# Expert 2 of a routed mixture on its chosen 1024 tokens, with its token order computed earlier

## The edit

Expert 2 joins the packed experts. Its rows are scaled in blocks 19 to 23 and scattered at once. The places are computed from the ranks in block 19 instead of block 21, ahead of the special tokens' ranks, which move to blocks 21 to 24. Each chunk's transposing transfers wait for the scatters of the first 5, 8 or 9 tiles (`NEEDS`) instead of all nine. Two sets of semaphores are shared by experts of one parity. Expert 2's sums are evicted by ScalarE and gathered, where VectorE added them to `OUT`. GpSimd scales expert 7's tokens before the gathers of expert 4 instead of after them.

```diff
 LEAN = 2
-PACKED = range(RAW + 1, NEXP - 1)
+PACKED = range(RAW, NEXP - 1)
 PTILES = CAP // P
 PART = (0, 3, 6, PTILES)
+NEEDS = (0, 5, 8, TILES)
 OUT_PIECES = ((0, 3), (3, 5), (5, 7), (7, 9))
...
+            if e == RAW - 1:
+                return RAW, {7: (0, 1, 2), 8: (3, 4), 9: (5,), 10: (6,), 11: (7, 8)}.get(i, ())
             first = {0: (0, 1), 1: (2, 3), 2: (4, 5), 3: (6, 7), 4: (8,)}
             if e == RAW and 5 <= i <= 9:
                 return e + 2, first[i - 5]
-            return (e + 1 if e == RAW else e + 2), first.get(i, ()) if e + 2 in PACKED else ()
+            return (e + 1 if e == RAW else e + 2), first.get(i, ()) if RAW <= e and e + 2 in PACKED else ()
+        def rows_packed(e, c):
+            k = packed_before(e)
+            return packed_out[k % 2][c], 16 * (NEEDS[c + 1] - NEEDS[c]) * (k // 2 + 1)
...
                 first = {8: [(1, 0), (1, 1)], 9: [(1, 2), (1, 3)]}
-                second = {2: [(0, 4), (0, 5)], 10: [(1, 0), (1, 1)], 11: [(1, 2), (1, 3)]}
-                return (second if e else first).get(i, [])
-            if (e, i) == (RAW, 0):
-                return [(0, 4), (0, 5)]
+                return ({2: [(0, 4), (0, 5)]} if e else first).get(i, [])
             return [(1, i - 4)] if e == NEXP - 2 and 4 <= i <= 9 else []
...
                 sp.dma_start(routed[e][CAP:T, :], evicted[:, PTILES - 1, :]).then_inc(zeros_out, 16)
-            sp.wait_ge(rows_ready, 1)
-            sp.dma_start(score_rows.rearrange("e (s n) -> s e n", n=P), rows[0:TILES * NEXP, 1, :]
-                         ).then_inc(rows_out, 16)
-            sp.wait_ge(rows_out, 64)
             def load_scores(e, par):
-                if e > RAW:
-                    sp.wait_ge(xs_ready, NCH)
+                sp.wait_ge(rows_ready, 1)
+                sp.dma_start(score_rows.rearrange("e (s n) -> s e n", n=P), rows[0:TILES * NEXP, 1, :]
+                             ).then_inc(rows_out, 16)
+                sp.wait_ge(rows_out, 64)
+                sp.wait_ge(xs_ready, NCH)
                 sp.dma_start(sB[:, par, NSP:], score_rows[e:e + 1, :].to_broadcast([P, T])).then_inc(sB_in[par], 16)
                 sp.dma_start(sB[:, par, 0:NSP], raw_rows_sp[e:e + 1, :].to_broadcast([P, NSP])
                              ).then_inc(sB_in[par], 16)
             def load_packed(e, par):
-                sp.wait_ge(packed_out[e], 16 * TILES)
                 sp.wait_ge(u_mm, (e - 1) * NCH * HK)
                 for c in range(NCH):
+                    sp.wait_ge(*rows_packed(e, c))
                     a, b = PART[c] * P, PART[c + 1] * P
                     off = NSP if c == 0 else 0
...
-            load_scores(2, 0)
+                             ).then_inc(sums_stored(e)[0], 16)
+            load_weights(3, 1)
+            load_packed(2, 0)
             load_scores(NEXP - 1, 1)
-            load_weights(3, 1)
-            load_weights(4, 0)
...
-            def next_tokens(e, par):
-                if e == RAW:
-                    pool.wait_ge(xs_hi, e * (NCH * EK))
-                    pool.wait_ge(xs_lo, token_halves(e * (NCH * EK)))
-                else:
-                    pool.wait_ge(packed_out[e - 1], 16 * TILES)
-                pool.wait_ge(sB_in[par], 32 if e == RAW else 48)
+            def all_packed(e):
+                for c in range(NCH):
+                    pool.wait_ge(*rows_packed(e, c))
+            def last_tokens(e, par):
+                all_packed(PACKED[-2])
+                pool.wait_ge(sB_in[par], 48)
...
                     pool.wait_ge(row_lo, TILES * packed_before(e) + s + 1)
                     pool.indirect_dma_start(packed_rows[e], bass.IndirectOffsetOnAxis(place[:, s, e:e + 1], 0),
-                                            row_buffer(e)[:, s, :], None).then_inc(packed_out[e], 16)
+                                            row_buffer(e)[:, s, :], None
+                                            ).then_inc(rows_packed(e, sum(s >= n for n in NEEDS[1:]))[0], 16)
...
             def gather_sums(e):
-                pool.wait_ge(routed_out[e], 16 * NCH)
+                pool.wait_ge(*sums_stored(e))
                 if e == PACKED[0]:
                     pool.wait_ge(zeros_out, 16 * len(PACKED))
-                    pool.wait_ge(sums_read, RAW * (TILES + 1) + TILES)
...
             ins.then_inc(sp_tie_ready, 1)
-            pool.wait_ge(sm_ready, 1)
+            special_tokens(2, 0)
+            pool.wait_ge(rank_read, 1)
             steps.then(G.tensor_tensor(stay, keep[:], base.unsqueeze(2).to_broadcast([P, TILES, NEXP]), ALU.mult))
             G.tensor_tensor(stay, base.unsqueeze(2).to_broadcast([P, TILES, NEXP]), stay, ALU.subtract
                             ).then_inc(stay_ready, 1)
-            G.tensor_scalar(SMX, SM[:], SXS, 0.0, ALU.mult, ALU.add).then_inc(smx_ready, 1)
-            next_tokens(2, 0)
+            G.tensor_tensor(SM[:], SC[:, 1:], keep[:], ALU.mult).then_inc(sm_ready, 1)
             pool.wait_ge(place_ready, 1)
+            scatter_rows(RAW, range(TILES))
             for e in range(RAW, NEXP):
...
                     scatter_rows(e + 2, range(TILES))
+                if e == NEXP - 3:
+                    last_tokens(NEXP - 1, 1)
                 if e - 1 in PACKED:
                     gather_sums(e - 1)
-                if e == NEXP - 3:
-                    next_tokens(NEXP - 1, 1)
...
                     tokens_hi(1 - par if ahead else par, piece)
-                if e >= RAW:
+                if e:
                     to, pieces = row_pieces(e, i)
...
                     A.activation(wh[:, 1 - par, half], wst[:, 1 - par, half], ACT.Copy, scale=SW).then_inc(ew_hi, 1)
-                if n == 19:
+                if n == 22:
...
                                 allow[:, 1:], ALU.is_lt).then_inc(rank_read, 1)
-                for t in range(2):
-                    steps.did(V.tensor_tensor(allow_sp[:, t], allow[:, 0],
-                                              k16[:, K_SPSEL + t:K_SPSEL + t + 1].to_broadcast([P, NEXP]), ALU.mult))
                 dve.wait_ge(rank_read, 1)
                 for e in range(RAW):
                     steps.did(V.tensor_scalar(keep_s[:, e], keep[:, :, e], 1.0 / (ST_ * SW), None, ALU.mult))
-                V.tensor_tensor(SM[:], SC[:, 1:], keep[:], ALU.mult).then_inc(sm_ready, 1)
+            def scaled_scores():
+                V.scalar_tensor_tensor(out=SMX, in0=SC[:, 1:], scalar=SXS, in1=keep[:], op0=ALU.mult, op1=ALU.mult
+                                       ).then_inc(smx_ready, 1)
+            def special_room():
+                for t in range(2):
+                    ins = V.tensor_tensor(allow_sp[:, t], allow[:, 0],
+                                          k16[:, K_SPSEL + t:K_SPSEL + t + 1].to_broadcast([P, NEXP]), ALU.mult)
+                ins.then_inc(room_ready, 1)
...
-                if n == 22:
+                if n == 23:
                     copy_special_ranks()
-                if n == 23:
+                if n == 24:
                     take_specials()
                 if n == (NEXP * NCH - 1) * HK + 1:
                     special_outputs()
             def sums_beside(n):
-                for e, at_ in ((0, {18: (0, 3), 20: (3, 5), 21: (5, 7), 22: (7, 9)}),
-                               (1, {25: (0, 2), 26: (2, 3), 29: (3, 4), 30: (4, 5), 31: (5, 6), 32: (6, 7), 33: (7, 9)}),
-                               (2, {34: (0, 1), 35: (1, 3), 36: (3, 4), 37: (4, 5), 40: (5, 6), 41: (6, 7), 42: (7, 8), 43: (8, 9)})):
+                for e, at_ in ((0, {18: (0, 3), 21: (3, 5), 22: (5, 7), 24: (7, 9)}),
...
                 sums_beside(n)
+                if n == 18:
+                    scaled_scores()
+                if n == 19:
+                    places()
                 for ahead, piece in token_pieces(e, i):
                     dve.wait_ge(xs_hi, scaled_before(e + ahead) * (NCH * EK) + piece + 1)
                     tokens_lo(1 - par if ahead else par, piece)
-                if e >= RAW:
+                if e:
                     to, pieces = row_pieces(e, i)
                     for s in pieces:
                         rows_lo(to, s)
-                if e not in (0, NEXP - 1):
-                    first = e == 1
-                    if i == (8 if first else 6):
-                        dve.wait_ge(ew_hi, 5 if first else 5 + 2 * (e - 1))
-                        if first:
-                            dve.wait_ge(ew_lo, 12)
-                    for piece in ({8: (0,), 9: (1,), 10: (2, 3), 11: (4, 5)}.get(i, ()) if first else
-                                  (i - 6,) if 6 <= i else ()):
-                        weights_lo(1 - par, piece)
+                if e == 1 and i >= 8:
+                    dve.wait_ge(ew_hi, 5)
+                    weights_lo(0, i - 8)
+                if e == 2 and i < 2:
+                    weights_lo(0, 4 + i)
+                if 2 <= e < NEXP - 1 and i >= 6:
+                    dve.wait_ge(ew_hi, 5 + 2 * (e - 1))
```

(82 more changed lines are left out.)

## What the kernel has to compute

```python
def _L0_ffn_ref(x, wg, w1, w3, w2):
    ...
    xt = x.reshape(bz * slen, dim)
    scores = jax.nn.softmax(xt @ wg, axis=-1)
    top_scores, sel = jax.lax.top_k(scores.T, CAPACITY)
    token_idx = sel.reshape(-1)
    routed = xt[token_idx] * top_scores.reshape(-1, 1)
    routed = routed.reshape(NUM_EXPERTS, CAPACITY, dim)
    h = jax.nn.silu(jnp.einsum('ecd,edh->ech', routed, w1)) * jnp.einsum('ecd,edh->ech', routed, w3)
    routed_out = jnp.einsum('ech,ehd->ecd', h, w2).reshape(-1, dim)
    out = jnp.zeros_like(xt).at[token_idx].add(routed_out)
    return out.reshape(bz, slen, dim)
...
    h = h + _L0_ffn_ref(_layernorm(h, axis=-1), L0_ffn_wg, L0_ffn_w1, L0_ffn_w3, L0_ffn_w2)
    return h
```

## The kernel as it stood

| What | Value |
|---|---|
| median of 3 runs (lowest to highest) | 436.02 us (434.39 to 436.93) |
| profiled execution's own time; its span | 434.12 us; 432.3 us |
| busy: TensorE, VectorE, ScalarE, GpSimd | 403.1, 291.4, 204.3, 154.1 us |
| mean granted TensorE clock, 188.8 to 218.0 us | 0.94 |
| mean granted TensorE clock, 218 to 426 us | 1.00 |
| GpSimd's scaling for expert 2 (line 708), from 207.10 us | 6.92 us |
| GpSimd's gathers (line 761), 36 of them | 57.0 us |

### Its profile

One profiled execution on the slowest core, in us unless ns is written; L12 is line 12 of the kernel. 1 busy time (PEld: TensorE's weight loads), 2 busy tenths in 40 slices (PEclk: granted clock), 3 DMA queues, 4 the chain that ended last, 5 costly groups with the idle time before them and its releaser, 6 DMA issues.

```text
span 432.3 us, 7735 instructions
## 1 busy us (share of the span) xinstructions
PE 403.1 (93%) x2889; PEld 284.8 (66%) x2889; DVE 291.4 (67%) x665; ACT 204.3 (47%) x410; POOL 154.1 (36%) x160
## 2 busy tenths in 40 slices
PE   6969999998998898898799999999999998999995
PEld 5856667574585574566367677786786785586764
DVE  4878687986777648976987787646544458654454
ACT  5555654455234634422346635637634542843420
POOL 1262300300222403023617646106383287084282
PEclk9989999998999799999999999999999999999999
DMA  8913000000004006001442839039279163154155
GB/s 269 411 41 147 1 2 2 1 2 0 0 2 161 24 2 213 5 2 62 198 146 98 146 101 291 38 123 256 74 181 225 51 108 61 39 96 75 45 71 149
DMA packets 35954, 42.30 MB, mean 98 GB/s; under 512 B 20126, under 2 KB 29950, under 8 KB 34766
## 3 DMA queue, kind: packets, MB, share of 16 engines
q1 hardware_dynamic: 28974, 32.38, 24.1%
q0 software_dynamic: 6944, 9.44, 11.0%
HBM read 26.86 MB, written 10.76 MB: 87 GB/s over the span
## 4 chain that ended last, share of the span: by engine, by line
PE 60%; DVE 14%; issue 9%; POOL 7%; ACT 5%; DMA 3%; POOLq 0%; DVEq 0%; SPq 0%; ACTq 0%
PE bank L1450 15%; PE bank L1452 14%; PE bank L1451 14%; POOL front L761 6%; PE bank L1629 4%; PE bank L1767 3%; PE bank L1552 3%; DVE stats L1041 2%; DVE front_weights L1240 2%; DMA front<-routed,front 2%; DVE front L1232 2%; PE bank L1721 1%; ACT Y L940 1%; PE bank L1795 1%; DVE front L1033 1%
## 5 line engine op out<-in xcount | busy, mean ns | idle before, releaser
L1232 DVE SCALAR_TENSOR_TENSOR front<-bank,front 128x384 f32<-128x384 f32 (+2 forms) x88 | 46.6, 530 | 71.8 <-PE bank L1452 71.5
L850 ACT ACTIVATE front<-bank 128x384 f32<-128x384 f32 (+2 forms) x96 | 44.6, 465 | 74.4 <-PE bank L1452 64.7
L859 ACT ACTIVATE front_weights<-front 128x384 f16<-128x384 f32 (+2 forms) x88 | 44.4, 504 | 72.3 <-DVE front L1232 72.2
L1450 PE MATMUL bank<-front,wh 128*128 128x386 f16 (+2 forms) x240 | 77.3, 322 | 0.8 <-DVE front L1232 0.8
L1452 PE MATMUL bank<-front,wl 128*128 128x386 f16 (+2 forms) x240 | 77.5, 323 | 0.0
L1451 PE MATMUL bank<-front,wh 128*128 128x386 f16 (+2 forms) x240 | 77.4, 322 | 0.0
L761 POOL DMA_INDIRECT front<-routed,front x36 | 57.0, 1582 | 55.7 <-DMA routed<-front 46.0
L1450 PE MATMUL bank<-wh,front_weights 128*128 128x256 f16 x248 | 67.7, 273 | 1.8 <-DVE front L1139 1.2
L1240 DVE TENSOR_TENSOR front_weights<-front,front_weights 128x384 f16<-128x384 f32 (+2 forms) x88 | 53.4, 607 | 22.8 <-ACT front_weights L859 22.8
L1452 PE MATMUL bank<-wh,front_weights 128*128 128x256 f16 x248 | 67.6, 273 | 0.0
L1451 PE MATMUL bank<-wl,front_weights 128*128 128x256 f16 x248 | 67.6, 273 | 0.0
(11 more groups left out here) (242 smaller groups left out, 798.6 us busy)
## 6 DMA issues: line engine op xcount, KB each, us to landing
wst<-w SPq DMA_DIRECT2D x8, 1024.0 KB, 5.1
wst<-w SPq DMA_DIRECT2D x8, 512.0 KB, 6.6
routed<-front SPq DMA_DIRECT2D x8, 384.0 KB, 2.8
front<-xT SPq DMA_DIRECT2D x4, 576.0 KB, 8.0
wst<-wqkv SPq DMA_DIRECT2D x1, 1536.0 KB, 13.2
front<-xT SPq DMA_DIRECT2D x3, 384.0 KB, 5.4
front<-score_rows SPq DMA_DIRECT2D x2, 576.0 KB, 5.1
routed<-front SPq DMA_DIRECT2D x4, 256.0 KB, 2.6
```

Source lines behind the costliest of these rows:

```text
L850: A.activation(sg[:, m % 2, 0:w], hidden_bank(e, i, 0)[:, 0:w], ACT.Silu, scale=1.0 if is_lean(e, c) else 1.0 / (SXS * SW)).then_inc(silu_ ...
L859: A.activation(Hh[:, (par + c) % 2, m, 0:w], Tt[:, m % 2, 0:w], ACT.Copy).then_inc(h_hi, 1)
L1232: V.scalar_tensor_tensor(out=Tf[:, c, m, 0:w] if is_lean(e, c) else Tt[:, m % 2, 0:w], in0=hidden_bank(e, i, 1)[:, 0:w], scalar=ST_ * SW i ...
L1450: mm(out, ah, bh, start=start and i == 0, stop=False, skip_group_check=free)
```

## Timing with the edit

Faster: a run takes 1.2% less time than it did.

The changed kernel took 429.13 us (428.52 to 429.87, 4 runs), against 435.2 us before (432.73 to 436.93, 4 runs): a ratio of 0.988, with a 95% interval of 0.983 to 0.992. The profiled execution took 426.7 us of span instead of 432.3 us.

A forecast was written before the change was run, and what follows sets the result against it. TensorE was taken to bound the kernel from expert 1 to the end; 3.7 us of products plus 3 us of waits minus 1 us for the rows' path gave about 6 us less: 430 us, range 426.5 to 434.

The forecast's parts named there:

- a sum of about 6 us less: Whole kernel: 3.7 us from products plus 3 us from waits, less 1 us for the rows' new path.
- the half clock after it: Late in expert 1, TensorE's products after its wait for the places ran at half clock, costing up to 1.7 us.
- The products: Expert 2 on TensorE: 48 products narrowed to 256 columns save 2.4 us, twelve dropped save 1.3 us; 3.7 us together.
- The waits in expert 1: Late in expert 1: earlier places and no GpSimd scaling beside VectorE win 3 us of TensorE's waits and half clock.
- the wait of 2.0 us for the places: Late in expert 1, TensorE stands 2.0 us; the change computes the places three products earlier.
- the stretched operations of VectorE: Late in expert 1, VectorE's operations stretched under GpSimd's 6.92 us of scaling, which the change removes.
- The way of the rows to expert 2: Before expert 2's first product: scatters, transfers and landing end about 219.5, TensorE ready near 218; 1 to 1.5 us lost.
- a median landing of 5.2 us: Before expert 2's first product: the transposing transfers take 5.2 us to land, after two issues of 1.5 us each.
- Expert 7's scaling: Moving GpSimd's scaling of expert 7's tokens shifts a stall of some 2 us, no more.
- The nine further gathers: On GpSimd: nine more gathers, about 17 us, fit in its idle time.
- The other side: End of expert 1: VectorE makes rows 8 us later, TensorE waits at expert 2's chunks, half clock: 439 us; slower 0.08.

## Afterwards

### Why the prediction came out near the time, and which of its steps missed

The prediction was 430 us (426.5 to 434), from a sum of about 6 us less; the changed kernel took 429.1 us against 435.2 us. The total held, but one step named the wrong cost, another was too small, and a loss of 0.3 us was not in the sum. More was won from the waits than forecast (4.1 us for 3) and less from the products (3.3 us for 3.7), so the nearness of the total is in part luck. Parts of the gain are read below from traces, counted from one block late in expert 1 on, because the time up to there differs by up to 4.3 us between executions with nearly the same instructions.

**Main cause.** The gain has two halves. Expert 2 has one tile of 128 tokens less to multiply: with that tile put back alone, the kernel came 3.3 us later. And TensorE reaches expert 2 4.1 us earlier, because expert 2's tokens are no longer scaled by GpSimd beside VectorE and the places come before they are needed. In the kernel before, leaving out GpSimd's scaling alone, with all else in its old order, won 3.9 us; moving the places ahead alone won 2.6 us. Each of them shortens the same wait for the places and removes the half clock after it, so the two do not add up. The changed kernel with GpSimd's scaling put back was not run, so how its 4.1 us divide between the two stays open.

**The products, forecast at 3.7 us: right, a little too large.** 3.3 us were measured. The 12 products of the ninth output tile cost the 1.3 us forecast; the 48 narrower ones saved 2.0 us instead of 2.4, as TensorE waits 0.35 us for VectorE's gating once they are shorter.

**The waits in expert 1, forecast at 3 us: the right mechanism, too small.** 4.1 us were won. The prediction named the wait of 2.0 us for the places, the half clock after it (1.6 us in twelve products) and the stretched operations of VectorE, but counted 3 us for the wait and the clock and nothing for VectorE's own pace. A wait of 0.8 us for VectorE's gating at 210.32 us went as well, and a new one of 0.8 us, for the special tokens' room, came; together these make about 3.6 of the 4.1 us. VectorE was the engine that set this stretch: beside GpSimd's 6.92 us of multiplications four of its operations took 4.66 us, and 2.46 us without them. The Trainium skill, "SBUF — State Buffer", section "Who interferes with whom", states that a VectorE instruction with two inputs in SBUF contends with a GpSimd instruction that reads SBUF, and that the order of issue decides which of the two is blocked. On which operations suffer the trace agrees: the subtraction with both inputs there went from 0.55 to 1.22 and 1.34 us, while the sums, whose first input is in PSUM, took 0.87 us for two either way.

**The way of the rows to expert 2, forecast to cost 1 to 1.5 us: the step that failed.** The chain of scaled rows, scatters and transposing transfers was in time. The rows and scatters ran as counted (fifth scatter at 208.86 us, first transfer at 211.28), but the two transfers had landed when TensorE came at 217.53 us, at most 6.3 us after the first was issued; the prediction had added two issues and a median landing of 5.2 us, 8.2 us together. The term it had too large is the landing. With the transfers held back until TensorE had to wait for them, TensorE's first product started 4.9 us after the first of them was issued (221.79 to 226.71 us); from 211.28 us that gives 216.2 us, an estimate, 1.3 us before TensorE came. In its place 0.7 us was lost to VectorE: with two rows, two sums, a weight part and the special tokens' masks it had no gap between the first two blocks of expert 2, and with the masks (0.74 us) moved to a later block the 0.7 us came back. How little room the rows have is shown by waiting for all nine tiles instead of the first five: 438.05 us, slower than before the change.

**Expert 7's scaling, forecast to shift a stall of 2 us: right.** The stall of VectorE (an operation of 0.56 us that takes 5.87 us before and 6.08 us after) moved from expert 6 to expert 5; its cost went from 2.0 to 2.4 us. Without that scaling the changed kernel came 2.4 us earlier. The 0.3 us of difference was not in the sum.

**The nine further gathers, forecast at about 17 us in GpSimd's idle time: right.** They took 15 us (57.0 to 72.2 us), and up to the last block the traces leave no more than 0.2 us of loss that they could have made. After TensorE's last product the changed kernel took 4.9 us to its end against 4.4, which no run here explains.

**The other side, 439 us by rows that come 8 us late,** did not happen: the rows were in time. What late rows would have cost was measured another way: with the transfers waiting for all nine tiles TensorE stood 7.6 us, ran at half clock after it, and the kernel took 438.05 us.

### What to carry to other kernels

When work is handed from one engine to others, count what the engine that is relieved did to its neighbours while it ran: here GpSimd's multiplications were not on the path, and in the kernel before they cost 3.9 us by way of VectorE, more than the whole ninth tile with its 3.3 us. A chain of row, scatter and transfer could here be begun in the last blocks of the expert before, because the first chunk waits for the first five tiles only. Where executions differ by more than the effect in a part that the kernels share, compare traces from a common block on; the medians alone would have put the ninth tile at 1.4 us instead of 3.3.

### What the runs showed of the hardware beyond expectation

Six multiplications of GpSimd held up VectorE in two ways. From 207 us of the kernel before, VectorE went on between them, with four operations 2.2 us longer in all, and GpSimd took 6.92 us; from 323 us of the changed kernel, one operation of VectorE waited for all six, 6.08 us, and GpSimd took 5.94. In five traces with such a held operation (5.44 to 6.76 us long) it ended 0.4 us after GpSimd's last product, so its length followed from when it began, and the kernel lost more the longer it was, against the changed kernel without that scaling: 1.7 us at 5.44, 2.4 us at 6.08, 3.1 us at 6.76. What decides between the two ways was not tried. And the part ahead of block 19, late in expert 1, nearly the same in every kernel here, took from 198.2 to 202.4 us.
